# A graph layer's edge sweep: three table parts summed in PSUM, both masks in one comparison, 144 node columns a parcel

## The chip, the cores and the metric

One core of one Trainium2 chip runs the whole program. The metric is the device time of an execution in microseconds, the median of several.

## The reference, cut to what matters

```python
def _L1_gnn_ref(x, edge_index, edge_attr, u, batch, w1a, b1a, w1b, b1b, w2a, b2a, w2b, b2b):
    row, col = (edge_index[0], edge_index[1])
    h = jnp.concatenate([x[row], edge_attr], axis=1)
    h = relu(h @ w1a + b1a) @ w1b + b1b
    summed = segment_sum(h, col); counts = segment_sum(ones, col)
    agg = summed / jnp.maximum(counts, 1.0)[:, None]
    return relu(concatenate([x, agg]) @ w2a + b2a) @ w2b + b2b
...
h = jnp.maximum(_layernorm(x, axis=-1), 0.0)
x = x + _L0_gnn_ref(h, edge_index)
h = jnp.maximum(_layernorm(x, axis=-1), 0.0)
x = x + _L1_gnn_ref(h, edge_index, edge_attr_64, ...)
```

There are 12500 nodes of 64 features and 412500 edges (33 a node), sorted by target. `_L0_gnn_ref` sums x[src] over the edges of each target twice, with a relu between: sweeps one and two of the kernel. `_L1_gnn_ref` is sweep three: the first linear layer is split into a part of the node (a table P = h @ w1a[:64] + b1a, made once for all nodes) and a part of the edge (attribute @ w1a[64:]), so a message is relu(P[src] + A[edge]), and the messages and a 1 are summed by target. The layers behind it are linear and are applied to the sums.

## The kernel before, in words

Edges come in 403 groups of 1024 (8 tiles of 128). Sweep three deals with them in two ways.

**Parcels.** The last 192 groups form 48 parcels of four groups, 4096 edges in order of target. During sweeps one and two, GpSimd has sorted each parcel's rows A[edge] into 52 cells by source block in DRAM (`cells`; a cell is 128 slots of 65 words: 64 values, and one word with the source's number within a block of 256 nodes, the key, and the target relative to the parcel's first node). Cells 0 to 48 hold sources of a block of 256 nodes each, cells 49 and 50 sources in the parcel's own two blocks of 128. Sweep three reads the cells back two at a time. One *step* treats two cells, and a parcel has 26 steps. For step s:

- SyncE loads the two cells into `held` (13 of them, up to 4 in flight).
- TensorE, `cross` (L1218): a matmul turns the key of each slot into a row that is the same on all partitions; ScalarE, `copy_cross` (L915), copies it as bf16 into `spread_keys`.
- VectorE, `mask_pair` (L1736, L1737): the keys are compared with the partition's number and with that plus 128, into `masks[b][:, 0 and 1, :]`, one-hot matrices.
- TensorE, `fetch` (L1238, L1233 for cells 49 and 50, whose block's number is loaded into a register): masks x `thirds` gives P[src]. P is kept as three bf16 parts whose sum is the float32 value, `thirds[:, block, a, d]`, 192 columns in a row.
- VectorE, `sum_cells`: a reduce adds the three parts from PSUM (L1746), a comparison of `number` with the targets gives `hit_c`, 2 x SPREAD one-hot columns (L1752), an addition adds A[edge] (L1756).
- ScalarE, `relu_cells` (L921), makes the messages; TensorE, `scatter_cells` (L1250), adds messages-transposed x hits to the parcel's sums in PSUM bank 3, float32.

After 26 steps `add_parcel` (L1765) adds bank 3 to `sums` in SBUF, at a column that a register holds.

**Plain groups.** The first 211 groups are treated one at a time: GpSimd gathers P[src] from DRAM by eight indirect DMAs (L789) into one of three slots of `ring`, SyncE loads the attributes, TensorE multiplies them (L1260), VectorE adds both (L1782, which frees the slot) and compares the targets (L1784), ScalarE writes the next indices into the slot (L927) and makes the relu (L929), TensorE scatters (L1272), VectorE adds to `sums` (L1775).

**The order.** Every engine runs a loop of 24 passes; in one, 52 steps (two parcels) and nine plain groups (four in the last pass) are interleaved by hand. The plain parts stand at steps i * 52 // 9 plus a lag of 0 (multiply), 1 (take), 2 (ScalarE), 3 (scatter), 5 (add). Engines wait on counting semaphores. In each step:

- TensorE: fetch(s), scatter_cells(s-2), cross(s+2), plain parts.
- VectorE: sum_cells(s-1), mask_pair(s+1), plain parts.
- ScalarE: copy_cross(s+1), plain part, relu_cells(s-1).
- GpSimd only gathers; it may be three groups ahead of the addition at L1782.

Masks, hits and sums have two buffers (b = s % 2): `sum_cells` waits until the scatter two steps before has read its hits. At the start flags are worked out from the indices; if a parcel spans more than SPREAD nodes (or another assumption fails), `wide_cells` sends the whole sweep down a general path, which isn't touched.

## Time and profile before

| what | us |
|---|---|
| three runs | 5877.8, 5874.94, 5874.98; median 5874.98 |
| profiled execution, its own time | 5871.73 |
| its span, first to last instruction | 5870.0 |
| TensorE matmul busy | 4746.8 (81%) |
| VectorE busy | 4612.1 (79%) |
| GpSimd busy | 3914.8 (67%) |
| ScalarE busy | 3250.2 (55%) |

The share of busy time is over all stages; sweeps one and two lie before 3200 us, sweep three from about 3336 us, and the change concerns only that one. In the rows below, PE is TensorE, PEld its weight loads, DVE VectorE, ACT ScalarE, POOL GpSimd, and `key_words` is the region in SBUF from which masks, keys, hits and messages are all cut, as `stage_words` is that of the held cells. A row's duration includes the tail in which an instruction's result arrives, so the next of the same engine may start before it ends. An idle time before a row is followed by what ended it; "issue" is nothing that the profile shows.

### The profile page before, as it was taken

The page shows a single profiled execution, that of the slowest core. Times are in us where ns is not written, and L with a number is a line of the kernel's source. Part 1 is how long each engine was busy: PE and PEld are TensorE (multiplying, and loading weights), DVE is VectorE, ACT ScalarE, POOL GpSimd, SP SyncE. Part 2 cuts the span into 40 slices and gives each one's busy share as a digit, 9 for nine tenths or more (in the row PEclk, how much of TensorE's full clock was granted, in tenths as well). Part 3 has the DMA queues.
Part 4 walks back from the last instruction along what each step waited for, and adds up shares of the span by engine and source line. Part 5 has one row for each costly group of instructions (what it writes and reads, how often), then busy time and mean ns, then how long its engine had stood idle before and what let it go on. Part 6 is the DMA issues. An engine that isn't in the chain of part 4 may idle for free.

```text
span 5870.0 us, 237574 instructions
## 1 busy us (share of the span) xinstructions
PE 4746.8 (81%) x84724; PEld 4402.8 (75%) x84725; DVE 4612.1 (79%) x9533; ACT 3250.2 (55%) x6033; POOL 3914.8 (67%) x3742
## 2 busy tenths in 40 slices
PE   0669999999997999999998677777777777777778
PEld 0668888888886888888888566666666666666668
DVE  6677777777776777777776798989888898888894
ACT  1047777877877777777776333333333333333333
POOL 3727777777773777777775377777777777777750
PEclk6779999999998999999999699999999999999996
DMA  3033233333333343343321233333333333333321
GB/s 113 16 55 73 61 72 65 69 72 62 72 62 66 61 73 70 63 74 60 72 50 37 73 85 85 84 82 84 82 83 83 82 84 84 83 82 83 82 71 28
DMA packets 573330, 416.71 MB, mean 71 GB/s; under 512 B 144518, under 2 KB 467241, under 8 KB 572112
## 3 DMA queue, kind: packets, MB, share of 16 engines
q1 hardware_dynamic: 466364, 300.00, 23.3%
q0 software_dynamic: 106384, 109.91, 8.3%
...
## 4 chain that ended last, share of the span: by engine, by line
POOL 24%; DVE 22%; issue 21%; PE 19%; DMA 6%; DVEq 4%; ACT 3%; SPq 0%; POOLq 0%; ACTq 0%
POOL cells L775 20%; DVE key_words L1746 6%; DMA cells<-col_ab 5%; PE psum L1139 5%; DVE key_words L1737 3%; DVE key_words L1736 3%; PE psum L1250 2%; PE psum L1112 2%; DVE hit L1784 2%; DVE key_words L1756 2%; PE psum L1238 2%; DVE key_words L1752 2%; PE psum L1063 1%; POOL arena L769 1%; POOL edge_rows_b L769 1%
## 5 line engine op out<-in xcount | busy, mean ns | idle before, releaser
L789 POOL DMA_INDIRECT ring<-table,staged x1688 | 1758.8, 1042 | 723.7 <-issue 623.9
L1677 DVE TENSOR_TENSOR arena<-number_twice,key_words 128x2048 bf16<-128x2048 int16 (+1 forms) x1176 | 1219.1, 1091 | 7.5 <-issue 3.9
L775 POOL DMA_INDIRECT cells<-arena,stage_words x768 | 829.6, 1080 | 500.3 <-ACT arena L890 233.3
L885 ACT CAST rows<-psum 128x784 bf16<-128x784 f32 x1372 | 1047.6, 820 | 144.4 <-PE psum L1112 138.8
L885 ACT CAST x_rows<-psum 128x784 bf16<-128x784 f32 x1372 | 1044.0, 819 | 141.4 <-PE psum L1112 139.9
L1139 PE MATMUL psum<-thirds,rows 64*128 64x192 bf16 x19208 | 1093.4, 246 | 0.4 <-issue 0.4
L1139 PE MATMUL psum<-thirds,x_rows 64*128 64x192 bf16 x19208 | 1076.5, 245 | 9.8 <-issue 3.4
L1112 PE MATMUL psum<-arena 64*128 64x98 bf16 x18816 | 886.6, 208 | 240.2 <-ACT edge_rows_b L890 86.7
L775 POOL DMA_INDIRECT cells<-edge_rows_b,stage_words x768 | 818.3, 1066 | 350.4 <-issue 204.8
L921 ACT ACTIVATE key_words<-key_words 128x128 f32<-128x128 f32 x1248 | 388.2, 311 | 1100.6 <-DVE key_words L1756 1091.1
L1238 PE MATMUL psum<-thirds,key_words 128*128 128x192 bf16 x4800 | 612.8, 249 | 470.2 <-DVE key_words L1737 391.6
L1250 PE MATMUL psum<-key_words 128*65 128x160 f32 x4992 | 913.9, 307 | 83.7 <-DVE arena L1765 78.0
L1112 PEld LDWEIGHTS psum<-arena 64*128 64x128 bf16 x18816 | 650.2, 95 | 324.5 <-issue 297.4
L1139 PEld LDWEIGHTS psum<-thirds,x_rows 64*128 64x128 bf16 x19208 | 871.3, 137 | 22.5 <-issue 22.5
L1139 PEld LDWEIGHTS psum<-thirds,rows 64*128 64x128 bf16 x19208 | 881.0, 137 | 8.8 <-issue 0.6
L1238 PEld LDWEIGHTS psum<-thirds,key_words 128*128 128x128 bf16 x4800 | 374.7, 98 | 573.7 <-issue 566.6
L1746 DVE TENSOR_REDUCE key_words<-psum 128x128 f32<-128x384 f32 x1248 | 682.6, 547 | 82.3 <-issue 60.3
L1250 PEld LDWEIGHTS psum<-key_words 128*65 128x65 f32 x4992 | 629.4, 141 | 98.1 <-issue 93.3
L915 ACT CAST key_words<-psum 128x256 bf16<-128x256 f32 x1248 | 457.0, 366 | 348.7 <-PE psum L1218 291.9
L1752 DVE TENSOR_TENSOR key_words<-number,stage_words 128x320 f32<-128x320 int16 x1248 | 597.0, 478 | 9.9 <-PE psum L1250 6.1
L1686 DVE CAST x_rows<-psum 128x784 bf16<-128x784 f32 x196 | 190.9, 974 | 379.9 <-PE psum L1112 379.9
L1686 DVE CAST rows<-psum 128x784 bf16<-128x784 f32 x196 | 190.9, 974 | 334.3 <-PE psum L1112 334.3
...
## 6 DMA issues: line engine op xcount, KB each, us to landing
...
stage_words<-cells SPq DMA_DIRECT2D x1248, 65.0 KB
key_words<-in_attr SPq DMA_DIRECT2D x211, 256.0 KB
attr_now<-in_attr SPq DMA_DIRECT2D x192, 256.0 KB
ring<-table,staged POOLq DMA_INDIRECT x1688
...
```

The costliest lines, as they stand in the source:

```text
L775: pool.indirect_dma_start(cells.rearrange("d p (c w) -> (d p c) w", w=EDGE), bass.IndirectOffsetOnAxis(ap=slot_rows[:, c * TILES + t:c * T ...
L789: pool.indirect_dma_start(ring[:, r, j, :], None, tables[2], bass.IndirectOffsetOnAxis(ap=staged[:, r, j:j + 1], axis=0),).then_inc(gather ...
L885: nc.scalar.copy(slot_counts(b, q), quad_counts(unit_of(s, b, q))).then_inc(copied_a[k], 1)
L915: nc.scalar.copy(spread_keys[b], bank(6 + b, 2 * P)).then_inc(crossed_copied, 1)
L921: nc.scalar.activation(msg_c[b][:, :, 0:D], pre_c[b], ACT.Relu).then_inc(cell_msg, 1)
L1112: mm = pe.matmul(bank(2 * unit_of(s, b, q) + a)[:, m * NT:(m + 1) * NT], low_hits[i][a * RUN:(a + 1) * RUN, j // 2, :, j % 2], high_hits[i ...
L1139: mm = pe.matmul(bank(SUM_BANK + 2 * b + a, 3 * D), weights[part, :, c], thirds[part, c].rearrange("p a d -> p (a d)"), start=(c == 0), st ...
L1238: mm = pe.matmul(here, masks[b][:, j, k * P:(k + 1) * P], thirds[:, min(cell_of, SELF - 1) * 2 + j].rearrange("p a d -> p (a d)"), start=( ...
L1250: mm = pe.matmul(bank(3, SPREAD)[0:D + 1, :], msg_c[b][:, k, :], hit_c[b][:, k, :], start=(u == 0 and k == 0), stop=(u == PAIR - 1 and k = ...
L1677: nc.vector.tensor_tensor(hits, number_twice[:, 0:width_of, :].unsqueeze(1).to_broadcast([P, BATCH // 2, width_of, 2]), keys_of[:, keys_at ...
L1746: nc.vector.tensor_reduce(pre_c[b], cell_sums(b).rearrange("p k a d -> p k d a"), AX.X, ALU.add)\
L1752: nc.vector.tensor_tensor(hit_c[b], number[:].unsqueeze(1).to_broadcast([P, 2, SPREAD]), rel.to_broadcast([P, 2, SPREAD]), ALU.is_equal)
```

## The change

`fetch` makes, for each cell and mask, three matmuls of 64 columns into the same 64 columns of PSUM in place of one of 192, so that PSUM holds the sum of the three parts; the reduce goes, and the addition reads PSUM itself. Its hits are made ahead of the wait for the fetch. `mask_pair` is one comparison of 512 elements, against `lo_at` that now holds each number twice in bf16. SPREAD is 144 for 160: the hits have 288 elements, the scatter 144 columns, the parcel's addition 144.

```diff
--- before.py
+++ after.py
@@ -23,7 +23,7 @@
 CELLS = 52
 SELF = 49
 OF_PARCEL = 4
-SPREAD = 160
+SPREAD = 144
 EDGE = 65
 HELD = 13
 FLYING = 4
@@ -128,7 +128,7 @@
         upper = sb("upper", [P, P], BF16)
         ident_b = sb("ident_b", [P, P], BF16)
         lo_i = sb("lo_i", [P, 1], I32)
-        lo_at = sb("lo_at", [P, 2])
+        lo_at = sb("lo_at", [P, 2, 2], BF16)
         first_row = sb("first_row", [P, ND], I32)
         parcel_plan = sb("parcel_plan", [P, ND, 3], I32)
         attr_now = sb("attr_now", [P, TILES // 2 * TILE])
@@ -386,7 +386,7 @@
         crossed_copied = sem("crossed_copied")
         masked = sem("masked")
         fetched = sem("fetched")
-        thirds_summed = sem("thirds_summed")
+        pre_made = sem("pre_made")
         cell_msg = sem("cell_msg")
         cell_scattered = sem("cell_scattered")
         parcel_added = sem("parcel_added")
@@ -478,9 +478,6 @@
 
         def hot_at(trio):
             return hot[trio % 2].rearrange("p (m h u) -> p m h u", h=CELLS, u=2)
-
-        def cell_sums(b):
-            return bank(4 + b)[:, 0:2 * 3 * D].rearrange("p (k a d) -> p k a d", k=2, a=3)
 
         def quad_counts(u):
 
@@ -916,7 +913,7 @@
 
                 def relu_cells(s, n):
                     b = s % 2
-                    act.wait_ge(thirds_summed, n * (2 * STEPS) + s * 2 + 2)
+                    act.wait_ge(pre_made, n * STEPS + s + 1)
                     act.nop(nofuse=True)
                     nc.scalar.activation(msg_c[b][:, :, 0:D], pre_c[b], ACT.Relu).then_inc(cell_msg, 1)
 
@@ -1225,19 +1222,21 @@
                 pe.nop(nofuse=True)
                 for k in range(2):
                     cell_of = s % PAIR * 2 + k
-                    here = bank(4 + b)[:, k * 3 * D:(k + 1) * 3 * D]
+                    here = bank(4 + b)[:, k * D:(k + 1) * D]
                     if SELF <= cell_of < SELF + 2:
                         j = cell_of - SELF
                         block_of = pe.value_load(parcel_plan[0:1, bass.ds(n * 2 + s // PAIR, 1), 1 + j:2 + j], min_val=0,
                                                  max_val=NT - 1)
-                        mm = pe.matmul(here, masks[b][:, j, k * P:(k + 1) * P],
-                                       thirds[:, bass.ds(block_of, 1)].rearrange("p t a d -> p (t a d)"),
-                                       start=True, stop=True)
+                        for a in range(3):
+                            mm = pe.matmul(here, masks[b][:, j, k * P:(k + 1) * P],
+                                           thirds[:, bass.ds(block_of, 1), a, :].rearrange("p t d -> p (t d)"),
+                                           start=(a == 0), stop=(a == 2))
                     else:
                         for j in range(2):
-                            mm = pe.matmul(here, masks[b][:, j, k * P:(k + 1) * P],
-                                           thirds[:, min(cell_of, SELF - 1) * 2 + j].rearrange("p a d -> p (a d)"),
-                                           start=(j == 0), stop=(j == 1))
+                            for a in range(3):
+                                mm = pe.matmul(here, masks[b][:, j, k * P:(k + 1) * P],
+                                               thirds[:, min(cell_of, SELF - 1) * 2 + j, a, :],
+                                               start=(j == 0 and a == 0), stop=(j == 1 and a == 2))
                 mm.then_inc(fetched, 1)
 
             def scatter_cells(s, n):
@@ -1366,9 +1365,9 @@
             dve.wait_ge(pool_consts, 5)
             dve.wait_ge(cell_consts, 3)
             nc.vector.tensor_copy(ident_b[:], ident[:]).then_inc(cell_consts, 1)
-            nc.vector.tensor_copy(lo_at[:, 0:1], lo_i[:]).then_inc(cell_consts, 1)
+            nc.vector.tensor_copy(lo_at[:, 0, :], lo_i[:].to_broadcast([P, 2])).then_inc(cell_consts, 1)
             dve.wait_ge(cell_consts, 5)
-            nc.vector.tensor_scalar(lo_at[:, 1:2], lo_at[:, 0:1], float(P), None, ALU.add).then_inc(cell_consts, 1)
+            nc.vector.tensor_scalar(lo_at[:, 1, :], lo_at[:, 0, :], float(P), None, ALU.add).then_inc(cell_consts, 1)
 
             dve.wait_ge(dst_c_loaded, 16)
             nc.vector.tensor_copy(dst_t, dst_t.bitcast(I32)).then_inc(tile_index, 1)
@@ -1733,27 +1732,23 @@
                     b = s % 2
                     dve.wait_ge(crossed_copied, n * STEPS + s + 1)
                     dve.nop(nofuse=True)
-                    nc.vector.tensor_scalar(masks[b][:, 0, :], spread_keys[b], lo_at[:, 0:1], None, ALU.is_equal)
-                    nc.vector.tensor_scalar(masks[b][:, 1, :], spread_keys[b], lo_at[:, 1:2], None, ALU.is_equal)\
-                        .then_inc(masked, 1)
+                    nc.vector.tensor_tensor(
+                        masks[b].rearrange("p j (e u) -> p j e u", u=2),
+                        spread_keys[b].rearrange("p (e u) -> p e u", u=2).unsqueeze(1).to_broadcast([P, 2, P, 2]),
+                        lo_at[:].unsqueeze(2).to_broadcast([P, 2, P, 2]), ALU.is_equal).then_inc(masked, 1)
 
                 def sum_cells(s, n):
                     b, here = s % 2, held[s % HELD]
-                    dve.wait_ge(fetched, n * STEPS + s + 1)
-                    if s >= 2 or not (isinstance(n, int) and n == 0):
-                        dve.wait_ge(cell_msg, n * STEPS + s - 1)
-                    dve.nop(nofuse=True)
-                    nc.vector.tensor_reduce(pre_c[b], cell_sums(b).rearrange("p k a d -> p k d a"), AX.X, ALU.add)\
-                        .then_inc(thirds_summed, 1)
                     if s >= 2 or not (isinstance(n, int) and n == 0):
                         dve.wait_ge(cell_scattered, n * STEPS + s - 1)
                         dve.nop(nofuse=True)
                     rel = here.bitcast(I16).rearrange("p k (w u) -> p k w u", u=2)[:, :, D, 0:1]
                     nc.vector.tensor_tensor(hit_c[b], number[:].unsqueeze(1).to_broadcast([P, 2, SPREAD]),
                                             rel.to_broadcast([P, 2, SPREAD]), ALU.is_equal)
-                    dve.wait_ge(thirds_summed, n * (2 * STEPS) + s * 2 + 1)
+                    dve.wait_ge(fetched, n * STEPS + s + 1)
                     dve.nop(nofuse=True)
-                    nc.vector.tensor_tensor(pre_c[b], pre_c[b], here[:, :, 0:D], ALU.add).then_inc(thirds_summed, 1)
+                    nc.vector.tensor_tensor(pre_c[b], bank(4 + b, 2 * D).rearrange("p (k d) -> p k d", k=2),
+                                            here[:, :, 0:D], ALU.add).then_inc(pre_made, 1)
 
                 def add_parcel(parcel, plain):
                     begin = dve.value_load(parcel_plan[0:1, bass.ds(parcel, 1), 0:1], min_val=0, max_val=COLS - SPREAD)
```

How the instructions lie, on VectorE, in the loop's pass, from a plain group's addition to the taking of the next. `number,stage_words` is the comparison that makes hits, `key_words,stage_words` and `psum,stage_words` the addition of A[edge], `key_words,lo_at` a mask. Before:

```order
L1775 TENSOR_TENSOR arena<-arena,psum 65x64
L1746 TENSOR_REDUCE key_words<-psum 128x128 [waits fetched,cell_msg]
L1752 TENSOR_TENSOR key_words<-number,stage_words 128x320 [waits cell_scattered]
L1756 TENSOR_TENSOR key_words<-key_words,stage_words 128x128 [waits thirds_summed]
L1736 TENSOR_SCALAR key_words<-key_words,lo_at 128x256 [waits crossed_copied]
L1737 TENSOR_SCALAR key_words<-key_words,lo_at 128x256
L1782 TENSOR_TENSOR key_words<-psum,ring 128x512 [waits multiplied,gathered2_1]
L1784 TENSOR_TENSOR hit<-number,dst_rel 128x512
```

and now:

```order
L1770 TENSOR_TENSOR arena<-arena,psum 65x64
L1746 TENSOR_TENSOR key_words<-number,stage_words 128x288 [waits cell_scattered]
L1750 TENSOR_TENSOR key_words<-psum,stage_words 128x128 [waits fetched]
L1735 TENSOR_TENSOR key_words<-key_words,lo_at 128x512 [waits crossed_copied]
L1777 TENSOR_TENSOR key_words<-psum,ring 128x512 [waits multiplied,gathered2_1]
L1779 TENSOR_TENSOR hit<-number,dst_rel 128x512
```

The reduce and one of two mask comparisons are gone, the wait for `fetched` has moved from the front of the step to the addition, and between a mask and the next step's hits no instruction is left.

On TensorE, two steps further up in the pass with a plain group's multiply (`w_attr`) between them, before:

```order
L1238 MATMUL psum<-thirds,key_words 128x192 x4
L1250 MATMUL psum<-key_words 65x160 x2
L1218 MATMUL psum<-ident_b,stage_words 128x128 x2
L1260 MATMUL psum<-w_attr,key_words 128x128 x4
L1238 MATMUL psum<-thirds,key_words 128x192 x4
```

and now:

```order
L1237 MATMUL psum<-thirds,key_words 128x64 x12
L1249 MATMUL psum<-key_words 65x144 x2
L1215 MATMUL psum<-ident_b,stage_words 128x128 x2
L1259 MATMUL psum<-w_attr,key_words 128x128 x4
L1237 MATMUL psum<-thirds,key_words 128x64 x12
```

Twelve matmuls of 64 columns stand for four of 192. At the first of the two steps with a block's number in a register, before:

```order
L1238 MATMUL psum<-thirds,key_words 128x192 x2
L1231 TENSOR_LOAD parcel_plan
L1231 ISA x2
L1233 ISA
L1233 MATMUL psum<-thirds,key_words 128x192
```

and now:

```order
L1237 MATMUL psum<-thirds,key_words 128x64 x6
L1228 TENSOR_LOAD parcel_plan
L1228 ISA x2
L1231 ISA
L1231 MATMUL psum<-thirds,key_words 128x64
L1231 ISA
L1231 MATMUL psum<-thirds,key_words 128x64
L1231 ISA
L1231 MATMUL psum<-thirds,key_words 128x64
```

Each of the three matmuls has a register instruction of its own.

## Rows read from the trace of the kernel before

**Rows 1.** Busy time by stretch: PE, PEld, DVE, ACT, POOL, granted clock, DMA share, GB/s
```profile
3500.00:3900.00 400.00, 301.54 (x2903) 270.79 (x2902) 358.60 (x1147) 152.10 (x484) 301.54 (x294) 0.97 0.34 85
```

**Rows 2.** Groups of instructions, 3336 to 5760 us: busy, mean ns | idle before, releasers
```profile
L789 POOL DMA_INDIRECT ring<-table,staged x1678 | 1740.5, 1037 | 616.4 <-issue 516.6 <-ACT staged L927 99.8
...
L1746 DVE TENSOR_REDUCE key_words<-psum 128x128 f32<-128x384 f32 x1248 | 682.6, 547 | 82.3 <-issue 60.3 <-PE psum L1238 21.2
...
L1238 PE MATMUL psum<-thirds,key_words 128*128 128x192 bf16 x4800 | 612.8, 249 | 470.2 <-DVE key_words L1737 391.6 <-issue 69.2
L1752 DVE TENSOR_TENSOR key_words<-number,stage_words 128x320 f32<-128x320 int16 x1248 | 597.0, 478 | 9.9 <-PE psum L1250 6.1
...
L1784 DVE TENSOR_TENSOR hit<-number,dst_rel 128x512 f32<-128x512 int16 x211 | 142.8, 677 | 0.0
```

**Rows 3.** Timeline of plain steps, VectorE and TensorE: start, duration, what
```profile
4004.68 0.49 PE L1238 MATMUL psum<-thirds,key_words 128*128 128x192 bf16 x4
4005.01 0.71 PE L1250 MATMUL psum<-key_words 128*65 128x160 f32 x4
4005.55 0.27 PE L1218 MATMUL psum<-ident_b,stage_words 128*128 128x128 bf16 x2
...
4010.04 0.54 DVE L1746 TENSOR_REDUCE key_words<-psum 128x128 f32<-128x384 f32 x1
4010.51 0.47 DVE L1752 TENSOR_TENSOR key_words<-number,stage_words 128x320 f32<-128x320 int16 x1
4010.91 0.28 DVE L1756 TENSOR_TENSOR key_words<-key_words,stage_words 128x128 f32<-128x128 f32 x1
4011.11 0.27 DVE L1736 TENSOR_SCALAR key_words<-key_words,lo_at 128x256 bf16<-128x256 bf16 x1
4011.30 0.27 DVE L1737 TENSOR_SCALAR key_words<-key_words,lo_at 128x256 bf16<-128x256 bf16 x1
4011.50 0.54 DVE L1746 TENSOR_REDUCE key_words<-psum 128x128 f32<-128x384 f32 x1
```

**Rows 4.** Timeline, VectorE: first instruction of two passes of the loop in turn
```profile
4142.13 0.56 DVE L1746 TENSOR_REDUCE key_words<-psum 128x128 f32<-128x384 f32 x1 [3.00 <-issue]
...
4243.03 0.56 DVE L1746 TENSOR_REDUCE key_words<-psum 128x128 f32<-128x384 f32 x1 [2.92 <-issue]
```

**Rows 5.** Timeline: GpSimd's first and last gather of the sweep, and the sweep's end
```profile
3306.82 3.58 POOL L789 DMA_INDIRECT ring<-table,staged  x1 [104.59 <-issue]
...
5683.64 1.10 POOL L789 DMA_INDIRECT ring<-table,staged  x1 [0.30 <-issue]
...
5759.41 0.06 DVE L1820 MEMSET tick<- 128x1 f32 x1 [0.27 <-issue]
```

**Rows 6.** Timeline: single GpSimd DMAs, and what VectorE had under way beside two
```profile
3326.90 0.94 POOL L789 DMA_INDIRECT ring<-table,staged  x1 [0.30 <-issue]
...
4005.53 0.27 DVE L1736 TENSOR_SCALAR key_words<-key_words,lo_at 128x256 bf16<-128x256 bf16 x1
4005.53 0.95 POOL L789 DMA_INDIRECT ring<-table,staged  x1 [0.30 <-issue]
...
4010.85 1.16 POOL L789 DMA_INDIRECT ring<-table,staged  x1 [0.30 <-issue]
...
1000.84 1.21 DVE L1677 TENSOR_TENSOR arena<-number_twice,key_words 128x2048 bf16<-128x2048 int16 x1
...
1001.40 1.49 POOL L775 DMA_INDIRECT cells<-edge_rows_b,stage_words  x1 [0.30 <-issue]
```

**Rows 7.** Timeline of matmuls in other stages, and the granted clock (1.00) behind L1063's
```profile
1001.87 0.36 PE L1112 MATMUL psum<-arena 64*128 64x98 bf16 x8
...
235.24 10.74 PE L1063 MATMUL psum<-thirds,ident_b 128*128 128x96 bf16 x104 [0.39 <-DVE thirds L1487]
...
236.00:238.00 2.00, 2.00 (x23) 2.00 (x21) 1.00 0.06 16
...
4003.63 1.11 PE L1260 MATMUL psum<-w_attr,key_words 128*128 128x128 f32 x8
```

## The prediction

> **What bounds the kernel now.** I read first the busy times of a stretch inside the third sweep. The change touches only the third sweep, which lasts from 3336 to 5759 us of the span; in it VectorE is busy 90% of a 400 us stretch, TensorE 75%, GpSimd 75% [rows 1]. Then the groups of instructions of the sweep [rows 2]. GpSimd's 0.75 is deceptive: each of its DMAs is followed by 0.30 us in which it waits for nothing the profile shows (516.6 us over 1678), and it waits for ScalarE, that is for a slot that the other engines have yet to free, for 99.8 us only. So **two engines are nearly full**: VectorE, and GpSimd with 4% to spare. TensorE waits for VectorE's masks (391.6 us), so it isn't a third.
>
> Then the timeline of a plain step [rows 3]: VectorE starts reduce, hits, add, mask, mask and the next reduce at 4010.04, 10.51, 10.91, 11.11, 11.30 and 11.50: 1.46 us, without a gap. TensorE needs 4004.68 to 4005.82, 1.1 us. One pass of the loop (52 steps, two parcels, nine plain groups) takes 100.90 us, 4142.13 to 4243.03 [rows 4]: 52 x 1.46 = 76 of steps, the rest plain groups, parcel additions and 3.0 us at the loop's end. GpSimd's work for the same nine groups is 72 DMAs of 1.037 + 0.308 = 1.345 us = 96.8 us [rows 2]. There lies the forecast: **VectorE can lose a third of its work, and the pass can't fall by more than some 4 us**, unless GpSimd's own time changes.
>
> **VectorE.** The reduce goes: 0.47 us of issue. The hits shrink from 320 to 288 elements: from the reduce (384, 547 ns) and the hits (320, 478 ns) one element is 1.08 ns, so 0.035 less [rows 2]. That leaves 478 - 320 x 1.08 = 0.13 us of fixed time in each. The two mask comparisons (0.20 + 0.19 of issue) become one of 512 elements; its form is that of the comparison at L1677, whose 2048 elements take 1.21 us [rows 6], (1.21 - 0.13)/2048 = 0.53 ns an element, so 0.13 + 0.27 = 0.40 to 0.42 us, of which 0.34 until the next can start. Had it no fast form it would be one element in 1.08 ns, 0.68 us; I take 0.42, since both inputs are 2-byte pairs as there. The add now reads PSUM; the reduce's fixed part, which reads it too, is no larger than that of the hits, so 0.28 stays. A step: 0.36 + 0.20 + 0.34 = 0.90 for 1.46, 0.56 x 1248 steps = 700 us of VectorE's work.
>
> **TensorE.** Four loads and matmuls of 192 columns (0.33 us from start to start of what follows, 82 ns each [rows 3]) become twelve of 64. Per matmul the columns alone are 27 ns; from below 30. From above: the eight pairs at L1112 take 0.36 us, with the last one's duration of about 0.2 taken off 23 ns each [rows 7]; they use two halves of the array's rows side by side, so up to 45 ns for one. I take 35: 0.42 us for 0.33. The cell scatter has 144 columns for 160: 0.54 x 0.9 = 0.48. Together the step stays at about 1.1 us. In the steps with a dynamic block, four a pass, there are three register instructions and matmuls for one: 0.1 to 0.3 us each, at most 1.2 us a pass.
>
> **The cycle between engines.** The hits of a step wait for the scatter two before it, the mask comes behind hits and add, and the fetch of the step after waits for the mask. From the fetch's start: 0.42 fetch, 0.65 scatter with its tail, 0.1 until VectorE sees it, 0.36 hits, 0.20 add, 0.42 mask, 0.1: 2.25 us for two steps, 1.13 each. So VectorE, TensorE and this cycle allow 1.15 a step: 52 x 1.15 = 60, nine plain groups at 2.6 (VectorE's two instructions of 512 elements, 0.6 each, and an addition; TensorE's two of 0.95, as the eight at L1260 in 1.11 us show [rows 7]; partly beside each other; an estimate) = 23, 7 for the loop's end, the slow clock behind it and the parcels: **90 us a pass**.
>
> **GpSimd.** Below 90 lies only its undisturbed time, 72 x (0.94 + 0.30) = 89.6 [rows 6]. Measured is 1.037: 0.095 more. Rows 6 show from what. The DMA at 4010.85 begins beside hits and add (two SBUF inputs) and ends at 4012.01, 0.82 behind the add's end at 4011.19 [rows 3, 6]. One at 1001.40 meets L1677, which ends at 1002.05, and ends 0.84 behind it. But 4005.53 beside a mask comparison against a scalar takes 0.95. So a tensor_tensor with both inputs in SBUF holds GpSimd off to its end, the scalar comparison doesn't. **The change turns the harmless comparison into one of the kind that holds**, and the add (PSUM and SBUF) out of it. The wait for a block of length b that comes once in T is b²/2T on average. T is 100.9/52 = 1.94 now and about 1.9 then; the first 0.08 of an instruction lies under the one before. Before: hits and add run together, 0.60, and 0.6 of L1784 once in 5.8 steps: (0.36 + 0.06)/(2 x 1.94) = 0.11 for the 0.095 measured. After: hits 0.365 and mask 0.33 apart, and 0.97 where L1784 runs into hits: (0.13 + 0.11 + 0.14)/3.8 = 0.10; with mask and hits always run together (0.70): 0.155. Scaled by 0.095/0.11 that is 0.09 to 0.14, unscaled up to 0.16. I take 0.135, +0.04, near the upper end, because plain steps at 1.15 leave little gap between mask and hits. 1688 x 0.04 = +68 us.
>
> The sum, on GpSimd: it ran from 3306.8 to 5684.7 [rows 5], 2378 us. Off go the 99.8 of waiting, since the others now need 90 a pass; on come 68: 2346, so it ends at 5653. Behind its last group come the landing (2) and 34 steps of 1.15 with the last parcel: 45 us, where now it is 75, since it runs ahead. The sweep ends at 5698 instead of 5759.4: **-61 us**. 5871.7 (the profiled execution) becomes 5811; the three runs' median is 3 above that execution: **5814**. The other stages stay. Only a handful of setup instructions differ.
>
> The Trainium skill, "SBUF — State Buffer", section "Who interferes with whom", says the same of two SBUF inputs against a GpSimd instruction that reads SBUF. It also says tensor_scalar can hold the pair, in its two-port modes; by that the removed comparisons would be a relief, the packed one a wash, and the sum -128 as in the second rival. The row at 4005.53 speaks against it.
>
> **Rivals.**
> 1. *Load-bound fetch (slower).* A pair of load and matmul doesn't get shorter with its columns, and stays at today's 82 ns or at the 102 ns of L1063 (96 columns, 10.74 us for 104, at a granted clock of 1.00, that is 2.4 GHz [rows 7]). TensorE's step is then 0.98 + 0.48 + 0.11 = 1.58; a pass 52 x 1.58 + 9 x 1.87 + 8 = 107, 6.2 more than now, x 23.5 = +146: 6020; at 102 ns 6310. It decides from 72 ns a pair. Against: the 23 ns of L1112, and L1063's scattered columns where thirds' 64 lie side by side. 7%. The Trainium skill, "TensorE: Matmul & The Clock Gate", section "Back-to-back issue gap", has about 81 ns for such pairs at 128 columns, which would be this rival's first case.
> 2. *GpSimd isn't held more than now.* +0: 2278 us, sweep end at 5630, -129: 5746. For: the add leaves the block. 18%.
> 3. *GpSimd is held as in the worst case,* 0.165 (mask and hits in one block, falling in step with the DMAs): 1688 x 0.07 = +118, sweep end at 5748 to 5755: 5863 to 5870, no change that counts. 13%.
> 4. *VectorE is the only bound*: the pass falls to 90, -10.9 x 23.5 = -256: 5618. It needs GpSimd undisturbed, at 89.6 a pass. 3%.
> 5. *Slow mask* (0.68 us, holding): the wait is (0.13 + 0.36 + 0.14)/3.8 = 0.17, or 0.25 with the hits behind it in one block; with -100 and -30 for the rest that is from no change to +130, around 5930. 4%.
> 6. *The parcel doesn't fit*: one wider than 144 nodes sends the whole sweep down the general path, many hundred us. 4096 edges at 33 a node are 124 nodes, and in the given inputs the widest parcel spans 130. Under 1%.
>
> **The numbers.** The forecast, 5780 to 5850, has 54%. A measurement tells 0.2% or 12 us from no change. Faster: forecast, rivals 2 and 4, 75%; the same: rival 3, 13%, slower: 1, 5 and 6, 12%. The range goes from just below rival 2 (where the wait's lower bound of 0.09 lies) to past no change, for rival 5's lower half and what the 45 and 90 us may be off: 5735 to 5885. Out are rivals 1 and 4 and half of 5.
>
> **What would show it.** Right: in the sweep GpSimd's wait for ScalarE close to nothing, VectorE waiting for the gathers at the addition that takes a plain group, VectorE at 65% busy, mean of GpSimd's DMA 1.06 to 1.09, packed mask 0.42, twelve matmuls in 0.5 to 0.6, a pass of 98 to 100 us, and the sweep's end 45 us behind the last gather. Wrong: a DMA mean that stays at 1.04 or lower (rival 2), GpSimd still waiting for ScalarE (the engines' cycle is longer than 1.15, then TensorE's fetch tells whether by rival 1), or a step with gaps on both GpSimd and VectorE, which I have no mechanism for.

## The result, and the profile after

The changed kernel takes 5745.28 us (median of four runs, 5742.23 to 5749.3) beside 5876.39 for the kernel before on the same chip: a ratio of **0.9773, 95% interval 0.9756 to 0.979**. Forecast were 5814 us, a gain of 61; measured are 131. The direction was right and the wide range, 5735 to 5885, holds the result; the narrower 5780 to 5850, given 54%, doesn't, and the size was out by more than a factor of two. The runs below were made on other chips too, where the kernel before takes 5874 to 5896; so kernels are compared by their ratio to it, 0.001 of which is 5.9 us.

The groups of instructions of the third sweep, 3336 to 5620 us, answer to [rows 2] (busy, mean ns | idle before, what ended it):

```profile
L786 POOL DMA_INDIRECT ring<-table,staged x1679 | 1737.1, 1035 | 511.7 <-issue 506.5 <-ACT staged L924 5.2
...
L1237 PE MATMUL psum<-thirds,key_words 128*128 128x64 bf16 x14318 | 646.5, 196 | 394.9 <-DVE key_words L1735 273.9 <-issue 120.9
...
L1746 DVE TENSOR_TENSOR key_words<-number,stage_words 128x288 f32<-128x288 int16 x1240 | 563.5, 454 | 492.6 <-PE psum L1249 421.3 <-issue 68.6
...
L1735 DVE TENSOR_TENSOR key_words<-key_words,lo_at 128x512 bf16<-128x512 bf16 x1241 | 516.2, 416 | 1.5 <-ACT key_words L912 0.6 <-issue 0.2
...
L1750 DVE TENSOR_TENSOR key_words<-psum,stage_words 128x128 f32<-128x128 f32 x1239 | 349.6, 282 | 0.4 <-PE psum L1237 0.4
...
L1777 DVE TENSOR_TENSOR key_words<-psum,ring 128x512 f32<-128x512 f32 x211 | 145.0, 687 | 135.1 <-DMA ring<-table,staged 110.6 <-PE psum L1259 22.3 <-issue 2.1
```

The reduce is gone. GpSimd's wait for ScalarE is 5.2 us where it was 99.8, and VectorE, which hardly waited, now waits 421.3 us for the scatter ahead of its hits and 110.6 for the gathers ahead of the plain group's addition. **The mean of GpSimd's DMA is 1035 ns where it was 1037.** In [rows 1]'s stretch VectorE's column has fallen from 358.60 to 261.83 of 400 us, the 65% forecast. The granted clock there is 0.93 for 0.97, whose price no run isolates:

```profile
3500.00:3900.00 400.00, 319.36 (x4741) 298.65 (x4738) 261.83 (x767) 164.58 (x506) 308.87 (x300) 0.93 0.37 88
```

The ends of the sweep (start, duration), to hold against [rows 5]:

```profile
3315.14 3.57 POOL L786 DMA_INDIRECT ring<-table,staged  x1 [104.67 <-issue]
...
5582.71 0.94 POOL L786 DMA_INDIRECT ring<-table,staged  x1 [0.30 <-issue]
...
5632.91 0.06 DVE L1815 MEMSET tick<- 128x1 f32 x1 [0.29 <-issue]
```

The gathers run from 3315.14 to 5583.65, 2268.5 us for 2378, and the sweep ends 49.3 us behind them for 74.7. That is 109.4 + 25.4 = 134.8 us less. It began 8.3 us later in this execution, and the rest of the program hardly moved. The page shows where the 109.4 come from. Its row of all 1688 gathers reads 1754.4 us in the DMAs and 618.8 between them, of which 613.6 "issue"; before, 1758.8 and 723.7, of which 623.9 issue and 99.8 for ScalarE. So 94.6 are the wait, 10.3 issue, and 4.4 the DMAs themselves, for which the forecast had +68.

A plain step, timeline of VectorE and TensorE, answers to [rows 3]:

```profile
4007.41 0.42 DVE L1735 TENSOR_TENSOR key_words<-key_words,lo_at 128x512 bf16<-128x512 bf16 x1
...
4007.74 0.46 DVE L1746 TENSOR_TENSOR key_words<-number,stage_words 128x288 f32<-128x288 int16 x1
...
4007.97 0.51 PE L1237 MATMUL psum<-thirds,key_words 128*128 128x64 bf16 x12 [1.77 <-DVE key_words L1735]
...
4008.31 0.42 DVE L1735 TENSOR_TENSOR key_words<-key_words,lo_at 128x512 bf16<-128x512 bf16 x1
...
4008.32 0.68 PE L1249 MATMUL psum<-key_words 128*65 128x144 f32 x4
...
4009.11 0.46 DVE L1746 TENSOR_TENSOR key_words<-number,stage_words 128x288 f32<-128x288 int16 x1 [0.38 <-PE psum L1249]
```

Mask to hits takes 0.33, the whole step on VectorE 0.90 (4007.41 to 4008.31), as worked out. Twelve matmuls take 0.51 to their end where four took 0.49. With the last one's own 0.196 taken off, that is (0.51 - 0.196)/11 = 29 ns each. Between mask and next hits there is no gap at 4007.74 and one of 0.38 us, behind the scatter, at 4009.11.

### The profile page after: what moved, and what is told of

Same layout as the page of the kernel before. It is cut to its first block, busy times and chain, and to the rows that moved or that the text cites. A ratio compares the mean times of both kernels' runs of the same rounds, so it can differ in the third digit from the quotient of the medians.

```text
span 5745.0 us, 251362 instructions
## 1 busy us (share of the span) xinstructions
PE 4737.7 (82%) x94516; PEld 4464.2 (78%) x94517; DVE 3953.9 (69%) x7037; ACT 3286.6 (57%) x6033; POOL 3917.8 (68%) x3742
## 4 chain that ended last, share of the span: by engine, by line
POOL 56%; issue 21%; PE 13%; DVE 4%; ACT 3%; DMA 3%; SPq 1%; POOLq 0%; DVEq 0%; ACTq 0%
POOL cells L772 25%; POOL ring L786 25%; PE psum L1136 3%; POOL arena L766 1%; POOL edge_rows_b L766 1%; POOL edge_rows_b L767 1%; PE psum L1060 1%; DMA cells<-col_ab 1%; POOL arena L767 1%; PE psum L1109 1%; PE psum L1249 1%; ACT edge_rows_b L887 1%; PE psum L1237 1%; ACT arena L887 1%; PE psum L1180 1%
## 5 line engine op out<-in xcount | busy, mean ns | idle before, releaser
L786 POOL DMA_INDIRECT ring<-table,staged x1688 | 1754.4, 1039 | 618.8 <-issue 613.6
L1237 PE MATMUL psum<-thirds,key_words 128*128 128x64 bf16 x14400 | 650.0, 196 | 395.0 <-DVE key_words L1735 273.9
L1249 PE MATMUL psum<-key_words 128*65 128x144 f32 x4992 | 887.9, 302 | 59.8 <-DVE arena L1760 55.5
L1237 PEld LDWEIGHTS psum<-thirds,key_words 128*128 128x128 bf16 x14400 | 559.9, 100 | 458.0 <-issue 446.7
L1746 DVE TENSOR_TENSOR key_words<-number,stage_words 128x288 f32<-128x288 int16 x1248 | 567.2, 454 | 495.1 <-PE psum L1249 423.2
L1249 PEld LDWEIGHTS psum<-key_words 128*65 128x65 f32 x4992 | 575.8, 143 | 66.1 <-issue 64.5
L1735 DVE TENSOR_TENSOR key_words<-key_words,lo_at 128x512 bf16<-128x512 bf16 x1248 | 519.1, 416 | 1.5 <-ACT key_words L912 0.6
```

The costliest lines, as they stand in the source:

```text
L786: pool.indirect_dma_start(ring[:, r, j, :], None, tables[2], bass.IndirectOffsetOnAxis(ap=staged[:, r, j:j + 1], axis=0),).then_inc(gather ...
L1237: mm = pe.matmul(here, masks[b][:, j, k * P:(k + 1) * P], thirds[:, min(cell_of, SELF - 1) * 2 + j, a, :], start=(j == 0 and a == 0), stop ...
L1249: mm = pe.matmul(bank(3, SPREAD)[0:D + 1, :], msg_c[b][:, k, :], hit_c[b][:, k, :], start=(u == 0 and k == 0), stop=(u == PAIR - 1 and k = ...
L1735: nc.vector.tensor_tensor(masks[b].rearrange("p j (e u) -> p j e u", u=2), spread_keys[b].rearrange("p (e u) -> p e u", u=2).unsqueeze(1). ...
L1746: nc.vector.tensor_tensor(hit_c[b], number[:].unsqueeze(1).to_broadcast([P, 2, SPREAD]), rel.to_broadcast([P, 2, SPREAD]), ALU.is_equal)
```

## The experiments

Theory A is the prediction's: GpSimd's gathers set the sweep's time, VectorE, TensorE and their cycle lie close below, and an instruction of VectorE with two SBUF inputs lengthens the gathers that meet it. Rival B says that the cycle of the engines (or VectorE's busy time) sets the time. Rivals C and D are named where they are used. Later expectations set the prediction's formula for the holds (blocks) against phases: that the gathers don't meet VectorE's blocks at random.

### Who sets the time

half_after and half_before: four of the eight gathers of a plain group are left out, and the addition that takes the group waits for half of the landings.

```diff
-                        for j in range(TILES):
+                        for j in range(TILES // 2):
...
```

> The changed kernel with four of the eight gathers of each plain group left out: half of the gathered rows of the plain groups' P are missing from what is added. GpSimd has half its work then and can set nothing. Theory A (GpSimd sets the time of the changed kernel): VectorE's 110.6 us of waiting for the gathers go, 5620 to 5650, and VectorE, TensorE and their cycle show a pass of about 92 us. Rival B (the cycle between the engines sets it): 5725 to 5745.

> The kernel before with four of the eight gathers of each plain group left out, as was done to the changed one: half of the gathered rows of P are missing from what is added. Theory A (before the change VectorE sets the time, GpSimd just does not): GpSimd's work halves and nothing comes of it, within 15 us of the kernel before. Rival D (GpSimd set the time before too): over 50 us less.

half_after has the ratio 0.9515 (0.95 to 0.953), half_before 0.9988 (0.9978 to 0.9998). So **before the change halving GpSimd's work gave 7 us (0.0012), after it 152 us (0.0258)**. Rivals B and D fall. half_after is 30 to 60 us below what A expected (5620 to 5650 of 5875 are ratios of 0.957 to 0.962). GpSimd now waits for ScalarE in half_after, and the first instruction of two passes shows the pace of the other engines alone:

```profile
L786 POOL DMA_INDIRECT ring<-table,staged x843 | 912.1, 1082 | 1182.3 <-ACT staged L924 977.9 <-issue 204.4
```

```profile
3976.62 0.46 DVE L1746 TENSOR_TENSOR key_words<-number,stage_words 128x288 f32<-128x288 int16 x1 [3.06 <-issue]
...
4067.52 0.46 DVE L1746 TENSOR_TENSOR key_words<-number,stage_words 128x288 f32<-128x288 int16 x1 [3.22 <-issue]
```

One pass is 90.90 us; the mean over thirteen passes between 3614 and 4791 is 90.45. The prediction had 90. In the changed kernel the mean over twelve passes (3634.86 to 4786.27) is 95.95, below the 98 to 100 forecast.

### The parts of the change, one by one

packed_alone is the kernel before with the packed mask; reduce_kept has packed mask and 144 columns, without the summation in PSUM; sum_alone only the summation; spread160 summation and packed mask, without the 144 columns; scalar_masks is the changed kernel with the two comparisons against a scalar back:

```diff
-                    nc.vector.tensor_tensor(
-                        masks[b].rearrange("p j (e u) -> p j e u", u=2),
...
+                    nc.vector.tensor_scalar(masks[b][:, 0, :], spread_keys[b], lo_at[:, 0:1], None, ALU.is_equal)
+                    nc.vector.tensor_scalar(masks[b][:, 1, :], spread_keys[b], lo_at[:, 1:2], None, ALU.is_equal)\
+                        .then_inc(masked, 1)
```

> The kernel before with the packed mask alone. Theory A: VectorE gives up 0.055 us in 1248 steps, 69 us; the packed mask adds a block of 0.33 us that holds, mean DMA 1.037 becomes 1.05 to 1.06, which uses up 20 to 40 of the 100 us that GpSimd has to spare: between 50 and 69 less, 5805 to 5825, with GpSimd's wait for ScalarE at 20 to 40 us. Rival B (the packed comparison holds nothing): mean DMA 1.037 or less, 5807, GpSimd's wait for ScalarE 30 to 40.

> The changed kernel without the summation in PSUM: four matmuls of 192 columns and the reduce are back; packed mask and 144 node columns stay. Theory A (two nearly full engines): VectorE's step is 1.46 - 0.035 - 0.055 = 1.37, a pass of 100.9 - 52 x 0.09 = 96.2 us; GpSimd's DMAs meet a block of 0.56 (hits and add, both in SBUF again) and one of 0.33 (mask): mean 1.04 to 1.06, a pass of 97 to 98. So 70 to 100 us less than before the change: 5775 to 5805. Rival B (VectorE's busy time alone counts): 0.09 x 1248 = 112 us less, 5765, and GpSimd waits for ScalarE as before.

> The kernel before with the summation in PSUM alone: 160 node columns and two scalar comparisons for the masks, as before. Theory A (GpSimd's gathers set the time; only instructions that hold them count): against the run with scalar masks, which differs in 144 columns alone, the hits hold 0.035 us longer, (0.365 x 0.365 - 0.33 x 0.33)/3.7 = 0.007 us a DMA, 11 us: ratio 0.974 to 0.978, as good as the whole change. Rival B (VectorE's busy time counts): 0.095 us more in a step than with the whole change, 1248 x 0.095 = 119 us worse, ratio 0.998.

> The changed kernel with its two comparisons against a scalar back in place of the packed mask; all else as in the change. Theory A (GpSimd's gathers set the sweep's time, and each VectorE instruction with two SBUF inputs lengthens those that meet it): the block of 0.34 us a step goes, 0.34 x 0.34 / (2 x 1.86) = 0.031 us of the mean DMA, 1.035 becomes 1.00 to 1.01, 1688 x 0.03 = 50 us less: 5685 to 5715, though VectorE's step is 0.06 us longer. Rival B (the cycle between the engines sets the time, the holds do not matter): 0.06 us more in each of 1248 steps, between none and all of it on the cycle: 5745 to 5820.

> The changed kernel with 160 columns, so packed mask and summation in PSUM alone. Blocks alone: the hits' block 0.035 us longer than at 144, +0.007 to +0.011 of the mean: 1.046 to 1.055, ratio 0.979 to 0.981. Phases: outside of that by 0.01 or more, and not in one line with 132, 138 and 144.

| kernel | summation in PSUM | mask | columns | ratio (95% interval) | us in 1688 DMAs, mean |
|---|---|---|---|---|---|
| before | no | scalar | 160 | 1 | 1758.8, 1.042 |
| packed_alone | no | packed | 160 | 0.9885 (0.9869 to 0.9901) | 1728.3, 1.024 |
| reduce_kept | no | packed | 144 | 0.9873 (0.9857 to 0.9888) | 1713.1, 1.015 |
| sum_alone | yes | scalar | 160 | 0.9775 (0.9759 to 0.979) | 1747.4, 1.035 |
| spread160 | yes | packed | 160 | 0.9837 (0.9822 to 0.9852) | 1793.5, 1.063 |
| scalar_masks | yes | scalar | 144 | 0.9739 (0.9722 to 0.9756) | 1739.3, 1.030 |
| changed kernel | yes | packed | 144 | 0.9773 (0.9756 to 0.979) | 1754.4, 1.039 |

While the reduce is there, VectorE sets the time. In packed_alone and reduce_kept GpSimd waits for ScalarE as before (104.6 and 116.1 us; A had 20 to 40 for packed_alone), and the packed mask's shorter time is all gain: 0.0115 is 68 us for the 69 worked out.

```profile
L789 POOL DMA_INDIRECT ring<-table,staged x1688 | 1728.3, 1024 | 694.4 <-issue 589.8 <-ACT staged L927 104.6
...
L1747 DVE TENSOR_REDUCE key_words<-psum 128x128 f32<-128x384 f32 x1248 | 684.7, 549 | 72.0 <-issue 61.9 <-PE psum L1238 6.3 <-PE psum L1233 1.9
```

```profile
L789 POOL DMA_INDIRECT ring<-table,staged x1688 | 1713.1, 1015 | 706.4 <-issue 590.2 <-ACT staged L927 116.1
...
L1747 DVE TENSOR_REDUCE key_words<-psum 128x128 f32<-128x384 f32 x1248 | 685.1, 549 | 97.9 <-issue 65.3 <-PE psum L1238 29.9
```

The 144 columns add nothing there that stands clear of the intervals (0.0012, 7 us). 44 us, 1248 x 0.035, were to be had by VectorE's busy time, and VectorE waits longer ahead of the reduce instead (97.9 for 72.0 us), for TensorE among others.

Once the reduce is gone, GpSimd sets the time, and the signs turn. **The summation alone gives the whole gain of the change (0.9775). The packed mask then costs**: 0.0062, 36 us, at 160 columns (spread160 against sum_alone), with 46 us more in the DMAs. At 144 it is 20 us (0.0034), where the two intervals just touch and the DMAs' sum has 15 us more, 22 in the changed kernel's second run (after_again, below). The fewer columns pay for it: 0.9837 to 0.9773. The result is three parts, of which one does everything and two cancel. sum_alone came out inside A's 0.974 to 0.978, far from rival B's 0.998. The two runs with the reduce came out inside A's times but missed its number for the mean (1.04 to 1.06; it fell to 1.024 and 1.015). packed_alone doesn't decide between A and its rival, which had the same 68 us and a mean that doesn't rise. scalar_masks missed too: A's 5685 to 5715 are the ratios 0.968 to 0.973, with a mean of 1.00 to 1.01, and 0.9739 and 1.030 were measured. Its timeline shows why:

```profile
3617.77 0.27 DVE L1735 TENSOR_SCALAR key_words<-key_words,lo_at 128x256 bf16<-128x256 bf16 x1
...
3617.82 1.24 POOL L786 DMA_INDIRECT ring<-table,staged  x1 [0.30 <-issue]
...
3617.96 0.28 DVE L1736 TENSOR_SCALAR key_words<-key_words,lo_at 128x256 bf16<-128x256 bf16 x1
```

This gather starts 0.05 us behind the first scalar comparison and takes 1.24: it ends at 3619.06, 0.82 behind the end of the second at 3618.24. Others that start 0.13 to 0.22 behind the first one's start take 0.95 (mean of 53). So a scalar comparison isn't harmless, as the row at 4005.53 [rows 6] had it. It holds, but in a short part of its time. That row couldn't decide it: its gather starts together with the comparison, and the two gathers of the changed kernel between 3600 and 4800 that start less than 0.02 us behind a packed mask's start take 0.94 to 0.95 as well. The rule of the Trainium skill that the prediction set aside ("SBUF — State Buffer", "Who interferes with whom": tensor_scalar can hold the pair too) is borne out so far. What the prediction drew from it, that the packed mask is a wash, isn't: the mask costs 20 to 36 us over the two scalar ones.

### What lengthens the gathers

scalar_hits makes the hits by two scalar comparisons as well, packed_scalar_hits the hits alone; spaced moves the plain group's addition to behind the next group's comparison of 512 elements:

```diff
-                    nc.vector.tensor_tensor(hit_c[b], number[:].unsqueeze(1).to_broadcast([P, 2, SPREAD]),
-                                            rel.to_broadcast([P, 2, SPREAD]), ALU.is_equal)
+                    for k in range(2):
+                        nc.vector.tensor_scalar(hit_c[b][:, k, :], number[:], rel[:, k, :], None, ALU.is_equal)
```

```diff
                             take_plain(i, n)
+                            if i:
+                                add_plain(i - 1, n, n * 2 + (s >= PAIR + 2))
                         i = plain_at(n, s, 5)
-                        if i is not None:
+                        if i is not None and (i == PLAIN - 1 or isinstance(n, int) and n * PLAIN + i == NP - 1):
```

> The changed kernel itself, beside the three others of this call, so that differences of half a per cent between them can be told on one chip. Both theories: the ratio to the kernel before stays at 0.976 to 0.979, mean DMA 1.03 to 1.04 us.

> The changed kernel with all three comparisons of a step made against scalars: two for the masks as before the change, two for the hits. Theory A, corrected by the run with scalar masks (a DMA's mean wait is the sum over kinds of the share that meets it times its wait; scalar comparisons hold for 0.02 to 0.07 where they are met, hits for 0.126 in 194 of 905, the plain group's comparison for 0.6 in 50 of 905): the hits' 0.027 of the mean mostly goes, 1.025 becomes 1.00 to 1.01, 25 to 40 us less than with scalar masks alone, unless two comparisons of 144 elements cost VectorE more than 0.1 us over one of 288. Rival B (the cycle of the engines): 0.05 us more in a step, the same or up to 60 us more than with scalar masks.

> The changed kernel with the packed masks kept and the hits alone made by two scalar comparisons: the fourth corner beside the changed kernel (0.9775), scalar masks (0.9739) and both (0.9628). Theory A with independent kinds: the masks' share of the mean, 24 us in 896 DMAs or 0.027, stays, the hits' 0.035 goes: mean DMA 1.005 to 1.015, ratio 0.966 to 0.969. Theory A with phases (where a DMA meets what depends on how the step's time and the DMA's 1.24 run against each other): the mean may come out anywhere from 0.98 to 1.03, and the ratio goes with it at 0.0029 for 0.01 us.

> The changed kernel with each plain group's addition (PSUM and SBUF) moved to behind the next group's comparison of 512 elements, so that this comparison and the next step's hits do not lie back to back. Nothing is added or removed. Theory A: the DMAs that meet the comparison and then the hits took 1.79; they become 1.42, some 20 of 892 in the stretch from 3600 to 4800, 40 to 50 in the whole sweep: 10 to 18 us less than the changed kernel of this call. Rival C (order on VectorE does not reach GpSimd): no difference.

| kernel | ratio (95% interval) | us in 1688 DMAs, mean |
|---|---|---|
| after_again | 0.9775 (0.9762 to 0.9788) | 1761.8, 1.044 |
| packed_scalar_hits | 0.9693 (0.9677 to 0.9709) | 1699.2, 1.007 |
| spaced | 0.966 (0.9647 to 0.9673) | 1693.4, 1.003 |
| scalar_hits | **0.9628** (0.9615 to 0.9641) | 1656.3, 0.981 |

```profile
L786 POOL DMA_INDIRECT ring<-table,staged x1688 | 1656.3, 981 | 621.5 <-issue 609.6 <-ACT staged L924 11.9
...
L1746 DVE TENSOR_SCALAR key_words<-number,stage_words 128x144 f32<-128x144 int16 x2496 | 637.2, 295 | 384.3 <-PE psum L1249 309.9 <-issue 70.1
```

scalar_hits puts *more* on VectorE (two of 295 ns for one of 454) and is 88 us faster than the changed kernel of the same call, with 105 us less in the gathers. Rival B can't give that. It is also 65 us faster than scalar_masks by the ratios, where A had 25 to 40 and a mean of 1.00 to 1.01 for the 0.981. packed_scalar_hits came out at the edge of A's 0.966 to 0.969, inside its 1.005 to 1.015. The time follows the DMAs' sum. spaced removes no instruction and gives 67 us, all of it in the DMAs (68), so rival C, by which VectorE's order doesn't reach GpSimd, falls as well. But A's 10 to 18 was far too small. I had counted only the gathers seen at 1.79. By the prediction's formula the block of 0.97 that becomes 0.6 once in 5.8 steps would give (0.94 - 0.36)/5.8/3.7 = 0.027 a DMA, 46 us. By the traces between 3600 and 4800, what the gathers took over 0.944 us each fell from 26.7 to 8.9 us for those that start beside the plain comparison, but also from 24.4 to 8.0 for those beside the mask, which nobody changed: 77 gathers start beside one where 180 did.

How that can be is seen in the timeline of the changed kernel, VectorE and GpSimd, behind two additions of a plain group (L1777), 483 us apart:

```profile
3658.24 0.68 DVE L1777 TENSOR_TENSOR key_words<-psum,ring 128x512 f32<-128x512 f32 x1
3658.84 0.68 DVE L1779 TENSOR_TENSOR hit<-number,dst_rel 128x512 f32<-128x512 int16 x1
3658.90 1.80 POOL L786 DMA_INDIRECT ring<-table,staged  x1 [0.30 <-issue]
3659.43 0.45 DVE L1746 TENSOR_TENSOR key_words<-number,stage_words 128x288 f32<-128x288 int16 x1
...
3660.91 0.41 DVE L1735 TENSOR_TENSOR key_words<-key_words,lo_at 128x512 bf16<-128x512 bf16 x1
3661.01 1.13 POOL L786 DMA_INDIRECT ring<-table,staged  x1 [0.30 <-issue]
...
4141.08 0.68 DVE L1777 TENSOR_TENSOR key_words<-psum,ring 128x512 f32<-128x512 f32 x1
...
4141.75 1.80 POOL L786 DMA_INDIRECT ring<-table,staged  x1 [0.30 <-issue]
...
4143.75 0.41 DVE L1735 TENSOR_TENSOR key_words<-key_words,lo_at 128x512 bf16<-128x512 bf16 x1
...
4143.85 1.13 POOL L786 DMA_INDIRECT ring<-table,staged  x1 [0.30 <-issue]
```

Both times the gather starts 0.66 behind L1777, meets comparison and hits, and takes 1.80, until 0.82 behind the hits' end (3659.88). Both times the next starts 2.77 behind L1777, 0.10 into the mask, and takes 1.13. **A held gather starts its successor at a fixed distance behind the block, 0.82 + 0.30, so it carries VectorE's beat into GpSimd's.** Between 3600 and 4800 a gather starts 2.74 to 2.81 behind L1777 in 63 of 112 groups; evenly spread arrivals every 1.33 would give 6. With spaced it is 7 of 116, and none of 927 gathers takes over 1.7, for 22 of 899.

Two blocks in a row need not hold a gather twice. Of the 44 gathers of the changed kernel between 3600 and 4800 that start beside a plain comparison with hits directly behind, 22 end 0.82 behind the hits' end and 20 behind the comparison's. All 20 beside a mask with hits directly behind end behind the mask's. In half_after the same place in the same two instructions gives 1.56, and 78 of 79 such gathers sit through both (first the changed kernel, then half_after):

```profile
3806.71 0.41 DVE L1735 TENSOR_TENSOR key_words<-key_words,lo_at 128x512 bf16<-128x512 bf16 x1
3806.75 1.19 POOL L786 DMA_INDIRECT ring<-table,staged  x1 [0.30 <-issue]
3807.05 0.45 DVE L1746 TENSOR_TENSOR key_words<-number,stage_words 128x288 f32<-128x288 int16 x1
...
3633.40 0.41 DVE L1735 TENSOR_TENSOR key_words<-key_words,lo_at 128x512 bf16<-128x512 bf16 x1
3633.44 1.56 POOL L786 DMA_INDIRECT ring<-table,staged  x1 [3.62 <-ACT staged L924]
3633.73 0.45 DVE L1746 TENSOR_TENSOR key_words<-number,stage_words 128x288 f32<-128x288 int16 x1
```

What decides between the two no run shows.

Do lengths count at all, then? The columns change the hits' length and little else:

> The changed kernel with 132 node columns a parcel for 144. Theory A with independent kinds: 24 elements, 0.026 us less in the hits' hold: 5 us, and 0 to 5 from the tail: 5 to 10 us, ratio 0.976. With phases: the step gets 0.03 us shorter where it isn't waiting for GpSimd, the mean DMA may move by 0.03 either way, 50 us. Rival B: 0.07 us off the cycle of two steps, 44 us less, with the mean DMA as it was.

> The changed kernel with 138 node columns, between the 144 of the change (mean DMA 1.039 and 1.044 in two runs, ratio 0.9773 and 0.9775) and 132 (1.016, 0.971). Blocks alone: the mean lies between them, 1.025 to 1.035, ratio 0.973 to 0.976. Phases: it may lie outside of them by 0.01 or more.

```profile
L786 POOL DMA_INDIRECT ring<-table,staged x1688 | 1715.8, 1016 | 619.0 <-issue 609.5 <-ACT staged L924 9.4
...
L1746 DVE TENSOR_TENSOR key_words<-number,stage_words 128x264 f32<-128x264 int16 x1248 | 535.6, 429 | 480.6 <-PE psum L1249 407.8 <-issue 69.9
```

```profile
L786 POOL DMA_INDIRECT ring<-table,staged x1688 | 1793.5, 1063 | 618.7 <-issue 613.5 <-ACT staged L924 5.2
...
L1746 DVE TENSOR_TENSOR key_words<-number,stage_words 128x320 f32<-128x320 int16 x1248 | 608.4, 488 | 509.0 <-PE psum L1249 437.5 <-issue 68.7
```

| columns | 132 | 138 | 144 | 160 |
|---|---|---|---|---|
| ratio | 0.971 | 0.9735 | 0.9773, 0.9775 | 0.9837 |
| mean DMA | 1.016 | 1.027 | 1.039, 1.044 | 1.063 |

They count, and in one line; "outside of the line by 0.01", as I expected of phases, isn't seen. But the line is steep, and blocks alone were right for 138 only: they had 0.976 for 132, and for 160 0.979 to 0.981 with a mean of at most 1.055. Rival B's 44 us for 132 are near the measured 37, but it had the mean as it was, and the DMAs lost 39 to 46 us. From 132 to 160 the hits grow by 59 ns (429 to 488) and the mean DMA by 47; the formula, block squared over twice the step, gives (0.40 x 0.40 - 0.34 x 0.34)/3.7 = 12, with the hits from start to start of what follows. The intervals at the two ends, 0.9695 to 0.9725 and 0.9822 to 0.9852, lie clear of the changed kernel's.

The traces say where the steepness sits. Take as held every start from 0.03 us behind the start of a mask, hits or plain comparison to 0.12 before its end, as the rows have it, until 0.12 before that end only. Between 3600 and 4800 this gives, as a mean wait per gather in ns (an unheld gather takes 944):

| columns | 132 | 138 | 144 | 160 |
|---|---|---|---|---|
| if starts were spread evenly | 54 | 55 | 56 | 61 |
| at the starts that the trace has | 58 | 69 | 78 | 99 |
| measured mean less 944 | 61 | 72 | 87 | 111 |
| share of starts that are held | 40% | 42% | 47% | 53% |

The longer instructions themselves are worth 7 ns. The rest is in where the gathers start: more and more of them start in a held place, while those places cover 35 to 37% of the time.

joined puts mask and hits always back to back, the case near which the prediction had set its 0.135:

```diff
+                            dve.wait_ge(fetched, m * STEPS + before + 1)
...
+                                dve.wait_ge(cell_scattered, m * STEPS + before - 1)
...
+                        if within(n, s + 1):
+                            mask_pair((s + 1) % STEPS, n + (s + 1) // STEPS)
+                        if within(n, s - 1):
+                            sum_cells(before, m)
...
```

> The changed kernel with the packed mask moved to directly ahead of the hits, both behind the wait for the scatter, so that mask and hits always lie back to back (0.70 us in one block), the case near which the prediction placed the step. The same instructions, and the fetch and the cell loads wait for the addition by its own semaphore. The cycle of two steps stays at about 2.25. Prediction's sum (a DMA's wait is the block squared over twice the step, step times unchanged): the mean rises by 0.04 to 0.06 over the 1.04 of the changed kernel: 1.08 to 1.10, 70 to 100 us more, ratio 0.989 to 0.995. Phases (the wait depends on how 1.24 a DMA runs against the step): no such number; the mean anywhere between 1.00 and 1.10, with the ratio at 0.9775 + 0.0029 for each 0.01 by which the mean is over 1.04.

```profile
L786 POOL DMA_INDIRECT ring<-table,staged x1688 | 1753.9, 1039 | 830.0 <-issue 611.8 <-ACT staged L924 218.2
...
L1737 DVE TENSOR_TENSOR key_words<-key_words,lo_at 128x512 bf16<-128x512 bf16 x1209 | 513.7, 425 | 860.8 <-ACT key_words L912 785.3 <-issue 69.8 <-PE psum L1239 5.3
```

It came out at 1.0203 (1.0189 to 1.0217), slower than before the change, so its time tells little on its question. VectorE waits 785 us for the key row copied by ScalarE ahead of the mask, GpSimd waits 218 for ScalarE, so the engines' cycle has become the bound. I had it at an unchanged 2.25 us. With steps that much longer the mean DMA stayed at 1.039. Its trace does answer whether mask and hits make one block: between 3600 and 4800, 167 gathers start 0.03 to 0.29 behind a mask with hits directly behind it, and all end 0.81 to 0.82 behind the mask's end, after 1.20 at most. None is held by the hits too.

### A better version

> The changed kernel with all three comparisons of a step against scalars, the plain group's addition behind the next group's comparison, and 132 columns. Theory A: almost nothing holds GpSimd but the plain groups' comparison (0.02 of the mean or less), mean DMA 0.96, 1688 x (0.96 + 0.30) + 55 = 2182; then the engines' own path of about 92 us a pass, a little less with 132 columns, sets the time: 5600 to 5650, ratio 0.953 to 0.961, with GpSimd waiting for ScalarE over 15 us. If the phases fall badly: as the scalar hits, 0.963.

> The scalar masks and scalar hits with 132 columns, without the moved addition: the moved addition is what differs from the version called best. If the fall of that one behind scalar hits alone (0.9646 for 0.9628) comes from the moved addition: 0.955 to 0.962, mean DMA 0.97 to 0.98. If it comes from 132 columns (scalar comparisons back to back at a shorter step): 0.963 to 0.966, mean DMA 0.99.

> Scalar masks, scalar hits and the moved addition at 144 columns: the corner that is left beside scalar hits alone (0.9628), with 132 columns (0.9651) and with 132 and the moved addition (0.9646). Blocks alone: the plain groups' comparison no longer runs into the hits, but scalar hits hold little: 0 to 8 us less than scalar hits alone, 0.9615 to 0.963. Phases: 0.958 to 0.967.

| kernel (all masks and hits scalar) | ratio (95% interval) | us in 1688 DMAs |
|---|---|---|
| scalar_hits, 144 columns | **0.9628** (0.9615 to 0.9641) | 1656.3 |
| scalar132 | 0.9651 (0.9637 to 0.9664) | 1679.5 |
| best: 132 and the moved addition | 0.9646 (0.9633 to 0.9659) | 1674.5 |
| scalar_spaced: 144 and the moved addition | 0.9661 (0.9646 to 0.9676) | 1680.2 |

scalar_hits stays the fastest, 0.0147 or 86 us below the change. best missed A's 0.953 to 0.961 and its mean of 0.96 (992 ns); scalar132 and scalar_spaced came out in the ranges given for the columns as the cause and for phases. Both edits that helped with tensor_tensor hits, 67 and 38 us, do nothing or a little harm here, and the DMAs' sum lies 18 to 24 us higher with them. Which phases they fall into I didn't take apart.

## Why the prediction was right or wrong

**What bounds the kernel: right.** VectorE before, GpSimd after, shown by the two kernels with half the gathers. The engines' pass of 90 measured 90.45. VectorE's step of 0.90 and its 65% came out exactly, the packed mask took 416 ns for 0.42, the twelve matmuls 29 ns each for 35, the tail 49 us for 45, and the wait of 99.8 for ScalarE is gone but for 5.2.

**The term that failed: GpSimd's holds, "+0.04 us a DMA, 1688 x 0.04 = +68 us".** It measured -4 (1758.8 to 1754.4), and these 72 us are the whole error, 70 by the medians. Between the two profiled executions it is 64 (125 us for 61): 10 more come from less issue, and 5 of the wait that stayed, 4 of the tail and 8 of the sweep's later start go the other way. Three things were wrong in it.

1. *The choice near the upper end*, "because plain steps at 1.15 leave little gap between mask and hits". Of 646 hits between 3600 and 4800, 165 follow a mask at once, a quarter; 112 follow the plain comparison, 111 the addition of a plain group into `sums`, and the other 258 a mask after a wait, mostly for the scatter. I had put TensorE's and the cycle's pace down as a mean and then taken each step to have it. And mask and hits back to back weren't one block of 0.70: of 183 gathers that started beside a mask none took over 1.19, nor did any of the 20 of them whose mask has hits right behind it, nor one of 167 in joined. The kernel before had both cases: of 213 gathers that start beside hits, 166 end 0.82 behind the add's end, as the one at 4010.85 [rows 6], and 45 behind the hits' own. And behind the L1677 that the gather at 1001.40 meets [rows 6], a second one runs from 1001.97 to 1002.94, which didn't hold it. In half_after gathers held by both are there, at 1.33 to 1.56. The pieces of the block were too long too: a gather is held if it starts 0.03 to 0.29 behind the mask's start, 0.26 us, not 0.33.
2. *The formula.* It wants gathers that arrive at random, and they don't: 63 of 112 groups have one at the same place. It fitted the kernel before (0.11 for 0.095), and one fit had made me trust it. Its lower end, 0.09 to 0.10 with mask and hits apart, is near the 0.095 measured in the changed kernel too, but by luck: held places alone give 56 ns for evenly spread starts, and where the gathers start brings the rest. For the length of the hits it is four times too flat.
3. *One sum for edits of opposite sign.* At 160 columns the change does lengthen the gathers: 1758.8 to 1793.5, +35 of the +68. The 144 columns take 32 to 39 back. The prediction gave the 16 columns 0.035 us in the hits and saw no more in them than that.

**The rivals.** Rival 2, "GpSimd isn't held more than now", named 5746 and 5745 was measured; the DMA mean that stays at 1.04 or lower was the sign that the prediction had given for it. Its time was right; its reason, that the add leaves the block, was not isolated. Rivals 1, 4, 5 and 6 are out: a pair takes 29 ns, VectorE isn't the bound, the mask has its fast form, the general path isn't taken. The 81 ns of the Trainium skill ("TensorE: Matmul & The Clock Gate", "Back-to-back issue gap") isn't seen for 64 columns here; the trace decides. Rival 3's 0.165 is not reached: the highest mean with all gathers in place is spread160's 1.063, 0.12 over the undisturbed 0.94. By the sum of the prediction with -4 for +68 and its own other terms, the forecast would have been 5814 - 72 = 5742.

**What stays open**: why more gathers start in held places as the hits get longer. That held gathers take over VectorE's beat, so that a longer block shifts all that follow and not only the one that meets it, fits the rows, but it is argued and not shown. Open too are what decides whether a gather goes on between two blocks, and why the moved addition helps with one kind of hits and not with the other.
